# Attention stage of a four-layer graph network: table rows worked in parts of one, one and two tiles, block maxima behind the joins, scores split by a bit mask

## The chip, the cores and the metric

The kernel runs on one core of a Trainium2 chip. The metric is the device time of one execution in microseconds (us), the median of the runs. TensorE (PE, with its weight loads PEld), VectorE (DVE, here Vector), ScalarE (ACT), GpSimd (POOL) and SyncE (SP) each work their own list of instructions in order and wait for each other by semaphores. POOL and SP issue DMA transfers.

## The reference

Four message-passing layers over 50,000 nodes and 25,000 edges run one after the other. The change touches the third one's attention: for every edge there are eight scores (one for each head), and messages are summed at the target node with softmax weights over all edges with this target.

```
a = einsum('ehk,hk->eh', smooth_leaky(alpha), alpha_dot)
amax = segment_max(a, edge_dst, num_segments=n)
a = exp(a - amax[edge_dst])
a = a / (segment_sum(a, edge_dst, num_segments=n)[edge_dst] + 1e-12)
ns = segment_sum(vs * a[..., None], edge_dst, num_segments=n)
nv = segment_sum(vv * a[..., None, None], edge_dst, num_segments=n)
```

## The kernel before

`attention_phase` works 49 blocks of 512 edges. A block is four tiles of 128 edges, one edge to a partition. A table in DRAM (`agg`) holds for every target node the weighted sums so far (168 numbers), and for each of the eight heads the largest score so far: 176 numbers a row. For each block the stage finds the largest score per target inside the block, weighs and sums the block's messages per target, fetches the targets' rows from the table, brings both to a common maximum, adds them and sends the rows back. As the next block may have the same targets, its rows are fetched only when all rows of the block before have been written.

The order is written out by hand. Each engine has a list of (lag, step) for `long_pipeline`; in round m it works its steps in the order of the list, each for block m - lag. So one round holds steps of several blocks, and a step waits for all that stands ahead of it in its engine's list. The rounds run from 0 to 57. The lists stand at the end of each engine's part of the function. The steps that matter here, with their lines:

- On Vector: `rise(g)` for half g of a block's table rows (two tiles each): the new maximum (L1908) and the `gap` of the old maximum and of the block's to it (L1910), after the half's rows have been fetched. `join(g)`: the old sums times their share into `kept` (L1923), the block's sums times theirs into `part` (L1924), their sum into `new` (L1926), after ScalarE has made `share`. `largest(t)`: for tile t the maximum over 128 columns for each head out of PSUM (`top`, L1870). `once` (L1879) keeps each target's maximum for one edge alone. `biggest` (L1885 to L1893) works out each edge's target maximum. `weighted` (L1899) multiplies the messages by their weights. `split` (L1853 to L1863) splits the scores into three bfloat16 pieces that add up to them, in seven operations.
- On ScalarE: `copied` (L1938) copies the transposed pieces out of PSUM, and waits for PE's transposes. `shares(g)` (L1973) takes the exponential of the gap. `summed` (L1965) copies the block's sums out of PSUM. `weights` (L1960), `equal` (L1954) and `masks` (L1944, L1949) make the weights and the masks of equal targets.
- On PE: `turn_rows` (L1989) transposes the pieces of the scores. `spread(t)` (L2002, L2004) writes the scores of the tile's block into `pm`, which has two PSUM buffers for four tiles; spread 2 therefore waits for maximum 0, spread 3 for maximum 1. `add_up` (L2025) sums the messages per target, `across` (L2016) brings the maxima together across tiles.
- On POOL: `fetch` issues four indirect reads (L1824, one for each tile) when every send of the block before has landed. `send` issues four indirect writes (L1830), two behind each join.
- On SP: the plain loads (scores, indices, values) and the row copy of the transposed scores.

The lists:

```
Vector: (6, biggest), (7, weighted), (4, largest(0)), (9, rise(0)), (4, largest(1)), (9, join(0)),
        (9, rise(1)), (4, largest(2)), (9, join(1)), (4, largest(3)), (4, once), (1, split)
ScalarE: (8, summed), (2, copied), (6, weights), (9, shares(0)), (9, shares(1)), (4, equal), (3, masks)
PE: (2, turn_rows), (4, spread(0)), (4, spread(1)), (4, spread(2)), (7, add_up), (4, spread(3)), (5, across)
POOL: (9, fetch), (9, send)
SP: (3, to_row), (0, load), (2, load_first), (5, load_late), (6, load_cidx)
```

Of the kernel before, what the change touches and what calls it, by code (L numbers as in the profile page):

```python
# [16 lines left out]
BF16 = mybir.dt.bfloat16  # L17
I32 = mybir.dt.int32
U32 = mybir.dt.uint32
ALU = mybir.AluOpType  # L20
# [1668 lines left out]
def attention_phase(nc, dram, table, wt):  # L1689
# [6 lines left out]
    with ExitStack() as ctx:  # L1696
# [8 lines left out]
        first = each(R, sb, "first", [P, T])  # L1705
        cidx = each(R, sb, "cidx", [P, T], U32)
        three = each(2, sb, "three", [P, T, 3, H])
        piece = sb("piece", [P, 2, T, H], BF16)
        rest = sb("rest", [P, 2, T, H])
        attT = each(2, sb, "attT", [3 * H, B], BF16)  # L1710
        ones = sb("ones", [P, P], BF16)
        one = sb("one", [P, 1])
# [42 lines left out]
        msg_ok = sem("msg_ok")  # L1755
        c_ps = sem("c_ps")
        sum_ok = sem("sum_ok")
        old_in = each(2, sem, "old_in")
        nm_ok = sem("nm_ok")
        gap_ok = sem("gap_ok")  # L1760
        share_ok = sem("share_ok")
# [5 lines left out]
        def fence(eng):  # L1767

            eng.sem_inc(turn, 1)

        def by_head(a):
            return a.rearrange("p t (h k) -> p t h k", h=H)

# [5 lines left out]
        @block.sync  # L1779
        def _(sp):  # L1780
            def load(i, r, k, parts):
                sp.wait_ge(split_ok, due(7 * (i - 3)))
                fence(sp)
                sp.wait_ge(far_ok, due(T * (i - 3)))
                fence(sp)
                sp.dma_start(att[r][:], dram["val"][bass.ds(i, 1), :, :, 160:168].rearrange("a p t c -> (a p) t c")).then_inc(loaded[r], 16)
                sp.dma_start(tidx[r][:], dram["dst_t"][bass.ds(i, 1)].rearrange("a p t -> (a p) t")).then_inc(loaded[r], 16)
                sp.dma_start(trow[r][:], dram["dst_r"][bass.ds(i, 1)].broadcast_to([P, B])).then_inc(loaded[r], 16)

            def load_late(i, r, k, parts):  # L1790
                sp.wait_ge(msg_ok, due(i - 3))
                fence(sp)
                sp.dma_start(val[r][:], dram["val"][bass.ds(i, 1)].rearrange("a p t c -> (a p) t c")).then_inc(late[r], 16)

            def load_first(i, r, k, parts):
                sp.wait_ge(lone_ok, due(i - 3))
                fence(sp)
                sp.dma_start(first[r][:], dram["first"][bass.ds(i, 1)].rearrange("a p t -> (a p) t")).then_inc(first_in[r], 16)

            def load_cidx(i, r, k, parts):  # L1800
                sp.wait_ge(sent, due(16 * T * (i - 3)))
                fence(sp)
                sp.dma_start(cidx[r][:], dram["cidx"][bass.ds(i, 1)].rearrange("a p t -> (a p) t")).then_inc(cidx_in[r], 16)

            def to_row(i, r, k, parts):
                u = r % 2
                sp.wait_ge(attT_ok, i + 1)
                fence(sp)
                sp.wait_ge(m_ps, due(T * (i - 1)))
                fence(sp)  # L1810
                sp.dma_start(arow[u][0:3], attT[u][:]).then_inc(row_in[u], 16)

            sp.wait_ge(blank, 8)
            long_pipeline(sp, ((3, to_row), (0, load), (2, load_first), (5, load_late), (6, load_cidx)))

        @block.gpsimd
        def _(pool):
            def fetch(i, r, k, parts):
                pool.wait_ge(cidx_in[r], 16 * (k + 1))
                fence(pool)  # L1820
                pool.wait_ge(sent, 16 * T * i)
                fence(pool)
                for t in range(T):
                    pool.indirect_dma_start(old[r][:, t, 0:W], None, table, bass.IndirectOffsetOnAxis(ap=cidx[r][:, t:t + 1], axis=0)).then_inc(old_in[t // 2], 16)  # L1824

            def send(i, r, k, parts):
                for t in range(T):
                    pool.wait_ge(new_ok, 2 * i + t // 2 + 1)
                    fence(pool)
                    pool.indirect_dma_start(table, bass.IndirectOffsetOnAxis(ap=cidx[r][:, t:t + 1], axis=0), new[r % 2][:, t, :], None).then_inc(sent, 16)  # L1830

            long_pipeline(pool, ((9, fetch), (9, send)))
            pool.wait_ge(sent, 16 * T * NB)

        @block.vector
        def _(v):
# [2 lines left out]
                v.memset(top[u][:, :, H:H + 1], 1.0).then_inc(blank, 1)  # L1839
            v.memset(ones[:], 0.0).then_inc(blank, 1)  # L1840
            v.memset(one[:], 1.0).then_inc(blank, 1)
            v.wait_ge(blank, 6)
# [4 lines left out]
            def split(i, r, k, parts):  # L1847

                u = r % 2
                v.wait_ge(loaded[r], 48 * (k + 1))  # L1850
                v.wait_ge(split_ok, 7 * i)
                v.wait_ge(turned, due(i - 1))
                v.tensor_copy(piece[:, 0], att[r][:]).then_inc(split_ok, 1)  # L1853
                v.wait_ge(split_ok, 7 * i + 1)
                v.tensor_tensor(rest[:, 0], att[r][:], piece[:, 0], ALU.subtract).then_inc(split_ok, 1)
                v.wait_ge(split_ok, 7 * i + 2)
                v.tensor_copy(piece[:, 1], rest[:, 0]).then_inc(split_ok, 1)
                v.tensor_copy(three[u][:, :, 0, :], piece[:, 0]).then_inc(split_ok, 1)
                v.wait_ge(split_ok, 7 * i + 4)
                v.tensor_tensor(rest[:, 1], rest[:, 0], piece[:, 1], ALU.subtract).then_inc(split_ok, 1)  # L1860
                v.tensor_copy(three[u][:, :, 1, :], piece[:, 1]).then_inc(split_ok, 1)
                v.wait_ge(split_ok, 7 * i + 6)
                v.tensor_copy(three[u][:, :, 2, :], rest[:, 1]).then_inc(split_ok, 1)  # L1863

            def largest(t):
                def f(i, r, k, parts):
# [32 lines left out]
                v.tensor_tensor(m[:, :, :, 0:K], by_head(val[r][:, :, 0:160]), m[:, :, :, K:K + 1].to_broadcast([P, T, H, K]), ALU.mult).then_inc(msg_ok, 1)  # L1899

            def rise(g):
                q = slice(2 * g, 2 * g + 2)

                def f(i, r, k, parts):
                    u = r % 2
                    v.wait_ge(old_in[g], 32 * (i + 1))
                    v.wait_ge(sent, due(16 * T * (i - 1)))
                    v.tensor_tensor(new[u][:, q, S:W], old[r][:, q, S:W], old[r][:, q, W:W + H], ALU.max).then_inc(nm_ok, 1)  # L1908
                    v.wait_ge(nm_ok, 2 * i + g + 1)
                    v.tensor_tensor(gap[:, q], old[r][:, q, S:W + H].rearrange("p t (j h) -> p t j h", j=2),  # L1910
                                    new[u][:, q, S:W].unsqueeze(2).to_broadcast([P, 2, 2, H]), ALU.subtract).then_inc(gap_ok, 1)
                return f

            def join(g):
                q = slice(2 * g, 2 * g + 2)

                def f(i, r, k, parts):
                    u = r % 2
                    n = 2 * i + g
                    v.wait_ge(share_ok, n + 1)  # L1920
                    v.wait_ge(sum_ok, i + 1)
                    v.wait_ge(new_ok, due(n - 1))
                    v.tensor_tensor(by_head(kept[:, q]), by_head(old[r][:, q, 0:S]), share[:, q, 0].unsqueeze(3).to_broadcast([P, 2, H, K + 1]), ALU.mult).then_inc(part_ok, 1)  # L1923
                    v.tensor_tensor(by_head(part[:, q]), by_head(sums[u][:, q]), share[:, q, 1].unsqueeze(3).to_broadcast([P, 2, H, K + 1]), ALU.mult).then_inc(part_ok, 1)  # L1924
                    v.wait_ge(part_ok, 2 * n + 2)
                    v.tensor_tensor(new[u][:, q, 0:S], kept[:, q], part[:, q], ALU.add).then_inc(new_ok, 1)  # L1926
                return f

            long_pipeline(v, ((6, biggest), (7, weighted), (4, largest(0)), (9, rise(0)), (4, largest(1)), (9, join(0)),
                              (9, rise(1)), (4, largest(2)), (9, join(1)), (4, largest(3)), (4, once), (1, split)))  # L1930

        @block.scalar
        def _(a):
# [27 lines left out]

            def summed(i, r, k, parts):
                a.wait_ge(c_ps, i + 1)
                a.wait_ge(new_ok, due(2 * (i - 1)))
                a.activation(sums[r % 2][:], pc[:, :, 0:S], ACT.Copy).then_inc(sum_ok, 1)  # L1965

            def shares(g):
                q = slice(2 * g, 2 * g + 2)

                def f(i, r, k, parts):  # L1970
                    a.wait_ge(gap_ok, 2 * i + g + 1)
                    a.wait_ge(new_ok, due(2 * i + g - 1))
# [3 lines left out]
            a.wait_ge(blank, 8)  # L1976
            long_pipeline(a, ((8, summed), (2, copied), (6, weights), (9, shares(0)), (9, shares(1)), (4, equal), (3, masks)))

        @block.tensor
        def _(pe):  # L1980
            pe.wait_ge(diag_ok, 1)
            pe.wait_ge(blank, 8)

            def turn_rows(i, r, k, parts):
                pe.wait_ge(split_ok, 7 * (i + 1))
                pe.wait_ge(attT_ok, i)
                fence(pe)
                for t in range(T):
# [826 lines left out]
```

## Time and profile before

| | us |
|---|---|
| median of 3 runs | 6019.58 (6019.22 to 6022.17) |
| span of the profiled execution, first to last instruction | 6011.6 |
| median less span | 8.0 |
| PE / DVE / ACT / POOL busy in the span | 5215.6 / 4268.3 / 3126.1 / 3985.2 |
| first fetch of the attention stage's table rows / start of its last send | 3185.5 / 3963.5 |

The attention stage is about an eighth of the span. A timeline row is: start in the span, time taken, engine, line, operation, result <- operands, shapes, count; in brackets how long the engine had been idle before it and what ended that. A matmul row of several instructions gives the time from the first one's start to the last one's end, and a following one may start before this end. The granted clock is the share of TensorE's full clock, 0.50 (1.2 GHz) or 1.00 (2.4 GHz). Matmul ends are modelled, so starts are compared with starts.

### The profile page before, as it was taken

Reading aid. Unit: us, or ns where it says so; the run is one execution under the profiler, and the core shown is the slowest. Engines: PE = TensorE matmul, PEld = TensorE weight load, DVE = VectorE, ACT = ScalarE, POOL = GpSimd, SP = SyncE. Lnnn points to the kernel's source line nnn. Section 1 sums busy time; section 2 is a strip of 40 time slices with the busy share of each in tenths; the row PEclk is TensorE's granted clock in tenths of the full one; section 3 lists DMA queues with packets and bytes.
Section 4 is the critical chain, followed back from the end, with each engine's and each line's share of the span. In section 5 each row is a group of like instructions: output and inputs, shape, how many; then the busy total and the mean of one; then the engine's idle time right before and its main releaser. Section 6 shows DMA issues by size and latency. Waiting matters only on the chain. (4 is left out here: it accounts for less than half of the span.)

```text
span 6011.6 us, 127002 instructions
## 1 busy us (share of the span) xinstructions
PE 5215.6 (87%) x29532; PEld 4036.3 (67%) x29580; DVE 4268.3 (71%) x14437; ACT 3126.1 (52%) x6748; POOL 3985.2 (66%) x4641
## 2 busy tenths in 40 slices
PE   8898976667999799699988888859999989999677
PEld 6555656664666599577666665648888867777676
DVE  3577757884454488688876777648888877777688
ACT  5333326663444366444444344337777754444688
POOL 8687876775888688776633555556666658887454
PEclk9799989997999899899997777779999989999899
DMA  8577776664666566454533333223333325454676
GB/s 318 138 123 118 120 107 221 215 198 103 128 132 132 148 229 228 133 163 156 163 134 80 90 91 87 80 78 111 109 109 112 112 88 85 86 87 71 221 255 214
DMA packets 547953, 836.99 MB, mean 139 GB/s; under 512 B 200220, under 2 KB 298612, under 8 KB 544436
## 3 DMA queue, kind: packets, MB, share of 16 engines
q1 hardware_dynamic: 397235, 666.91, 35.3%
q0 software_dynamic: 150528, 167.91, 16.7%
q8 instruction: 75, 1.23, 0.1%
q14 instruction: 115, 0.93, 0.1%
HBM read 464.00 MB, written 369.33 MB: 139 GB/s over the span
## 5 line engine op out<-in xcount | busy, mean ns | idle before, releaser
L1164 POOL DMA_INDIRECT xg<-x,gidx x588 | 608.8, 1035 | 245.1 <-issue 171.1
L340 POOL DMA_INDIRECT agg<-summed,cidx x392 | 633.5, 1616 | 206.9 <-issue 111.5
L423 DVE TENSOR_TENSOR pr<-pf,ws 128x512 f32<-128x512 f32 x196 | 135.4, 691 | 467.0 <-PE pf L510 368.7
L1339 ACT ACTIVATE ob<-po 128x416 f32<-128x416 f32 (+1 forms) x392 | 197.7, 504 | 353.8 <-PE po L1416 182.9
L1175 POOL DMA_INDIRECT agg<-summed,cidx x196 | 316.9, 1617 | 77.6 <-issue 57.3
L1824 POOL DMA_INDIRECT old_a<-agg,cidx_a x196 | 188.2, 960 | 262.0 <-DMA agg<-new_a,cidx_a 109.9
L1830 POOL DMA_INDIRECT agg<-new_a,cidx_a x196 | 194.1, 990 | 239.8 <-DVE new_a L1926 182.6
L539 PEld LDWEIGHTS pc<-ob,same 128*128 128x128 f32 x1960 | 273.8, 191 | 81.3 <-issue 81.3
L645 PE MATMUL pk_n<-wsb,xta_n 128*128 128x160 f32 x784 | 193.9, 330 | 130.7 <-DVE y_n L701 130.7
L1402 PE MATMUL ph<-esT,wsb 128*128 128x512 f32 x588 | 304.0, 599 | 2.6 <-DMA trow<-in_src_r 2.6
L539 PE MATMUL pc<-ob,same 128*128 128x161 f32 x1960 | 297.1, 306 | 5.5 <-ACT summed L477 5.5
L1870 DVE TENSOR_REDUCE top_a<-pm_a 128x8 f32<-128x1024 f32 x196 | 238.7, 1219 | 61.4 <-PE pm_a L2004 61.1
L517 PE MATMUL ph<-hs,wsb 64*128 64x512 f32 x392 | 234.8, 681 | 48.9 <-ACT ws L464 46.5
L1273 DVE TENSOR_TENSOR pr<-pf,ws 128x512 f32<-128x512 f32 (+1 forms) x245 | 168.4, 687 | 152.6 <-PE pf L1390 83.9
L2116 PE MATMUL pk_n<-wsb,xta_n 128*128 128x192 f32 x784 | 211.1, 351 | 74.1 <-ACT xtb_n L2131 74.1
L1325 ACT ACTIVATE ws<-ph 128x512 f32<-128x512 f32 x294 | 176.9, 602 | 172.2 <-PE ph L1402 168.6
L471 ACT ACTIVATE ob<-po 128x386 f32<-128x386 f32 x196 | 96.6, 493 | 325.6 <-PE po L527 322.2
L2565 POOL TENSOR_TENSOR rsa_n<-var_n,wsb 128x8 f32<-128x8 f32 x98 | 160.4, 1637 | 152.8 <-DVE var_n L2498 152.8
L325 POOL DMA_INDIRECT xg<-in_x,gidx x196 | 201.9, 1030 | 62.8 <-issue 60.4
L510 PE MATMUL pf<-ts,wsb 128*128 128x512 f32 x392 | 236.0, 686 | 2.9 <-ACT ts L450 2.8
L325 POOL DMA_INDIRECT xg<-x,gidx x196 | 195.3, 996 | 64.3 <-issue 60.4
L1973 ACT ACTIVATE share_a<-gap_a 128x32 f32<-128x32 f32 x98 | 22.5, 229 | 398.5 <-DVE gap_a L1910 398.5
(368 smaller groups left out, 18014.8 us busy)
## 6 DMA issues: line engine op xcount, KB each, us to landing
ar_n<-agg SPq DMA_DIRECT2D x194, 322.0 KB
agg<-zero SPq DMA_DIRECT2D x50, 768.0 KB
ar_n<-agg SPq DMA_DIRECT2D x97, 384.0 KB
agg<-zero SPq DMA_DIRECT2D x50, 704.0 KB
ar_n<-agg SPq DMA_DIRECT2D x97, 352.0 KB
agg<-zero_h SPq DMA_DIRECT2D x25, 1288.0 KB, 5.4
agg<-zero SPq DMA_DIRECT2D x50, 644.0 KB
x<-xn_n SPq DMA_DIRECT2D x97, 324.0 KB, 2.7
```

The costliest lines, as they stand in the source:

```text
L325: pool.indirect_dma_start(xg[r][:, t, :], None, x, bass.IndirectOffsetOnAxis(ap=gidx[r][:, t:t + 1], axis=0)).then_inc(gathered[r], 16)
L340: pool.indirect_dma_start(agg, bass.IndirectOffsetOnAxis(ap=cidx[r][:, t:t + 1], axis=0), summed[u][:, t, :], None, compute_op=ALU.add).th ...
L510: pe.matmul(pf[:], wt(f"f{g + 1}_{l}"), ts[r % 2][:, g, :], start=True, stop=True).then_inc(f_ps, 1)
L517: pe.matmul(ph[:], wt(f"w{g + 1}_{l}"), hs[NH - 1][:], start=True, stop=True).then_inc(w_ps, 1)
L539: last = pe.matmul(pc[:, t, 0:W], same[u][:, s, t * P:(t + 1) * P], ob[u][:, s, 32:32 + W], start=(s == t), stop=(s == T - 1))
L1164: pool.indirect_dma_start(xg[s][r][:, t, 0:XR], None, x, bass.IndirectOffsetOnAxis(ap=gidx[s][r][:, t:t + 1], axis=0)).then_inc(gathered[r ...
L1175: pool.indirect_dma_start(agg, bass.IndirectOffsetOnAxis(ap=cidx[r][:, t:t + 1], axis=0), summed[u][:, t, :], None, compute_op=ALU.add).th ...
L1339: a.activation(ob[u][:, t, :], po[:, t % 2, 0:TW], ACT.Copy).then_inc(ob_ok, 1)
L1402: pe.matmul(ph[:, (r + g) % 2 if l == 2 else 0], wt(f"w{g + 1}_{l}"), esT[r][:], start=True, stop=True).then_inc(w_ps, 1)
L1830: pool.indirect_dma_start(table, bass.IndirectOffsetOnAxis(ap=cidx[r][:, t:t + 1], axis=0), new[r % 2][:, t, :], None).then_inc(sent, 16)
L1870: v.tensor_reduce(top[u][:, t, 0:H], pm[t % 2][:], AX.X, ALU.max).then_inc(top_ok, 1)
L2116: pe.matmul(pk[u][:, t, 0:192], xta[u][:, t * P:(t + 1) * P], wt("na_3"), start=True, stop=False)
```

## The change

The table rows of a block are worked in three parts, tile 0, tile 1, and tiles 2 and 3, in place of two halves; each part has its own rise, share, join and fetch semaphore, and the sends of tiles 0 and 1 each wait for their own join. In Vector's list all rises and joins come first, and the four maxima come last. `once` works one block further back, ahead of the last join. In ScalarE's list `copied` comes first, then the three shares, then `summed`; `weights` comes last. PE's, POOL's and SP's lists keep their order. The split takes the upper 16 bits of a score by a bitwise AND with a constant tile in place of rounding to bfloat16, in four operations. The waits that count these semaphores are changed to match; these lines are left out of the diff below.

```
+        PARTS = (slice(0, 1), slice(1, 2), slice(2, T))
...
-                    pool.indirect_dma_start(old[r][:, t, 0:W], None, table, bass.IndirectOffsetOnAxis(ap=cidx[r][:, t:t + 1], axis=0)).then_inc(old_in[t // 2], 16)
+                    pool.indirect_dma_start(old[r][:, t, 0:W], None, table, bass.IndirectOffsetOnAxis(ap=cidx[r][:, t:t + 1], axis=0)).then_inc(old_in[min(t, 2)], 16)
...
-                    pool.wait_ge(new_ok, 2 * i + t // 2 + 1)
+                    pool.wait_ge(new_ok, 3 * i + min(t, 2) + 1)
...
+            v.memset(high[:], -65536).then_inc(blank, 1)
...
-                v.tensor_copy(piece[:, 0], att[r][:]).then_inc(split_ok, 1)
-                v.wait_ge(split_ok, 7 * i + 1)
-                v.tensor_tensor(rest[:, 0], att[r][:], piece[:, 0], ALU.subtract).then_inc(split_ok, 1)
-                v.wait_ge(split_ok, 7 * i + 2)
-                v.tensor_copy(piece[:, 1], rest[:, 0]).then_inc(split_ok, 1)
-                v.tensor_copy(three[u][:, :, 0, :], piece[:, 0]).then_inc(split_ok, 1)
-                v.wait_ge(split_ok, 7 * i + 4)
-                v.tensor_tensor(rest[:, 1], rest[:, 0], piece[:, 1], ALU.subtract).then_inc(split_ok, 1)
-                v.tensor_copy(three[u][:, :, 1, :], piece[:, 1]).then_inc(split_ok, 1)
-                v.wait_ge(split_ok, 7 * i + 6)
-                v.tensor_copy(three[u][:, :, 2, :], rest[:, 1]).then_inc(split_ok, 1)
+                v.tensor_tensor(three[u][:, :, 0, :].bitcast(I32), att[r][:].bitcast(I32), high[:], ALU.bitwise_and).then_inc(split_ok, 1)
+                v.wait_ge(split_ok, 4 * i + 1)
+                v.tensor_tensor(rest[:], att[r][:], three[u][:, :, 0, :], ALU.subtract).then_inc(split_ok, 1)
+                v.wait_ge(split_ok, 4 * i + 2)
+                v.tensor_tensor(three[u][:, :, 1, :].bitcast(I32), rest[:].bitcast(I32), high[:], ALU.bitwise_and).then_inc(split_ok, 1)
+                v.wait_ge(split_ok, 4 * i + 3)
+                v.tensor_tensor(three[u][:, :, 2, :], rest[:], three[u][:, :, 1, :], ALU.subtract).then_inc(split_ok, 1)
...
             def rise(g):
-                q = slice(2 * g, 2 * g + 2)
+                q = PARTS[g]
+                tiles = q.stop - q.start
...
-                    v.wait_ge(old_in[g], 32 * (i + 1))
+                    v.wait_ge(old_in[g], 16 * tiles * (i + 1))
...
             def join(g):
-                q = slice(2 * g, 2 * g + 2)
+                q = PARTS[g]
+                tiles = q.stop - q.start
...
-                    v.wait_ge(new_ok, due(n - 1))
+                    v.wait_ge(new_ok, due(n - 2))
...
-            long_pipeline(v, ((6, biggest), (7, weighted), (4, largest(0)), (9, rise(0)), (4, largest(1)), (9, join(0)),
-                              (9, rise(1)), (4, largest(2)), (9, join(1)), (4, largest(3)), (4, once), (1, split)))
+            long_pipeline(v, ((9, rise(0)), (9, rise(1)), (9, join(0)), (9, join(1)), (9, rise(2)), (5, once), (9, join(2)),
+                              (1, split), (6, biggest), (7, weighted), (4, largest(0)), (4, largest(1)), (4, largest(2)), (4, largest(3))))
...
-            long_pipeline(a, ((8, summed), (2, copied), (6, weights), (9, shares(0)), (9, shares(1)), (4, equal), (3, masks)))
+            long_pipeline(a, ((2, copied), (9, shares(0)), (9, shares(1)), (9, shares(2)), (8, summed), (4, equal), (3, masks), (6, weights)))
```

## Rows read from the trace of the kernel before

**Rows 1.** Windows, 3222.30 to 3855.49: length, busy time of each engine, granted clock, DMA share, GB/s.

```profile
3222.30:3855.49 633.19, 529.72 (x2933) 391.70 (x2972) 457.80 (x1108) 261.69 (x451) 319.40 (x328) 0.78 0.33 88
```

**Rows 2.** Waits, 3225 to 3825: total, times, longest.

```profile
ACT share_a L1973 <- DVE gap_a L1910: 300.4, 77, 9.0
DVE new_a L1908 <- DMA old_a<-agg,cidx_a: 100.6, 39, 6.3
...
ACT attT_a L1938 <- PE pa_a L1989: 47.8, 39, 1.6
```

**Rows 3.** Timeline of one round, 3523 to 3539.

```profile
3523.12 0.99 POOL L1824 DMA_INDIRECT old_a<-agg,cidx_a  x1 [2.24 <-DMA agg<-new_a,cidx_a]
...
3524.41 0.96 POOL L1824 DMA_INDIRECT old_a<-agg,cidx_a  x1 [0.30 <-issue]
...
3527.32 0.18 DVE L1908 TENSOR_TENSOR new_a<-old_a 128x16 f32<-128x16 f32 x1 [2.34 <-DMA old_a<-agg,cidx_a]
...
3532.55 0.51 DVE L1926 TENSOR_TENSOR new_a<-kept_a,part_a 128x336 f32<-128x336 f32 x1
...
3535.15 0.97 POOL L1830 DMA_INDIRECT agg<-new_a,cidx_a  x1 [0.30 <-issue]
...
3538.32 0.99 POOL L1824 DMA_INDIRECT old_a<-agg,cidx_a  x1 [2.20 <-DMA agg<-new_a,cidx_a]
```

**Rows 4.** Timeline, rounds 8 and 9, where the first table row is not yet worked.

```profile
3205.98 1.23 DVE L1870 TENSOR_REDUCE top_a<-pm_a 128x8 f32<-128x1024 f32 x1 [0.77 <-PE pm_a L2004]
...
3207.37 1.06 PE L2002 MATMUL pm_a<-arow_a,ones_a 128*128 128x512 bf16 x2
...
3208.95 3.02 PE L2025 MATMUL pc_a<-msg_a,same_a 128*128 128x168 f32 x20
...
3211.80 0.59 PE L2002 MATMUL pm_a<-arow_a,ones_a 128*128 128x512 bf16 x2
...
3212.66 4.12 PE L2016 MATMUL pg_a<-lone_a,same_a 128*128 128x9 f32 x32
...
3212.93 1.22 DVE L1870 TENSOR_REDUCE top_a<-pm_a 128x8 f32<-128x1024 f32 x1 [2.49 <-PE pm_a L2004]
...
3216.63 1.01 PE L1989 MATMUL pa_a<-wsb,three_a 128*24 128x128 f32 x4
...
3217.68 0.59 ACT L1938 ACTIVATE attT_a<-pa_a 24x512 bf16<-24x512 f32 x1 [4.95 <-PE pa_a L1989]
```

**Rows 5.** Timeline, end of the stage, 3899 to 3905: a half's rise and join, then biggest and weighted.

```profile
3899.55 0.17 DVE L1908 TENSOR_TENSOR new_a<-old_a 128x16 f32<-128x16 f32 x1 [5.88 <-DMA old_a<-agg,cidx_a]
...
3899.99 0.23 ACT L1973 ACTIVATE share_a<-gap_a 128x32 f32<-128x32 f32 x1 [6.75 <-DVE gap_a L1910]
3900.25 0.51 DVE L1923 TENSOR_TENSOR kept_a<-old_a,share_a 128x336 f32<-128x336 f32 x1 [0.29 <-ACT share_a L1973]
3900.68 0.50 DVE L1924 TENSOR_TENSOR part_a<-sums_a,share_a 128x336 f32<-128x336 f32 x1
...
3901.64 0.17 DVE L1908 TENSOR_TENSOR new_a<-old_a 128x16 f32<-128x16 f32 x1
...
3903.71 0.17 DVE L1885 TENSOR_SCALAR miss_a<-pg_a 128x16 f32<-128x16 f32 x1
...
3904.76 0.82 DVE L1899 TENSOR_TENSOR msg_a<-val_a,msg_a 128x640 f32<-128x640 f32 x1
```

**Rows 6.** Groups by line and form, 3225 to 3825: count, busy us, mean ns, idle before.

```profile
L1863 DVE COPY three_a<-rest_a 128x32 f32<-128x32 f32 x39 | 12.8, 329 | 1.3
...
L1855 DVE TENSOR_TENSOR rest_a<-att_a,piece_a 128x32 f32<-128x32 f32 x39 | 7.5, 193 | 1.3
```

**Rows 7.** Timeline: `add_up` in a middle round and near the end of the stage.

```profile
3526.60 3.01 PE L2025 MATMUL pc_a<-msg_a,same_a 128*128 128x168 f32 x20
...
3919.43 5.94 PE L2025 MATMUL pc_a<-msg_a,same_a 128*128 128x168 f32 x20 [9.26 <-ACT sums_a L1965]
```

**Rows 8.** Windows over these two bursts; columns as in rows 1.

```profile
3526.40:3533.00 6.60, 6.60 (x51) 6.15 (x50) 5.54 (x13) 2.61 (x5) 2.76 (x4) 1.00 0.17 49
...
3919.50:3925.30 5.80, 5.80 (x20) 5.43 (x20) 0.00 (x0) 0.00 (x0) 2.93 (x3) 0.50 0.14 47
```

More of the change, by code:

```diff
@@ L1707, in attention_phase @@
         three = each(2, sb, "three", [P, T, 3, H])
-        piece = sb("piece", [P, 2, T, H], BF16)
-        rest = sb("rest", [P, 2, T, H])
+        high = sb("high", [P, T, H], I32)
+        rest = sb("rest", [P, T, H])
         attT = each(2, sb, "attT", [3 * H, B], BF16)
@@ L1757, in attention_phase @@
         sum_ok = sem("sum_ok")
-        old_in = each(2, sem, "old_in")
+        old_in = each(3, sem, "old_in")
         nm_ok = sem("nm_ok")
@@ L1781, in load @@
             def load(i, r, k, parts):
-                sp.wait_ge(split_ok, due(7 * (i - 3)))
+                sp.wait_ge(split_ok, due(4 * (i - 3)))
                 fence(sp)
@@ L1811, in to_row @@
                 sp.dma_start(arow[u][0:3], attT[u][:]).then_inc(row_in[u], 16)
-            sp.wait_ge(blank, 8)
+            sp.wait_ge(blank, 9)
             long_pipeline(sp, ((3, to_row), (0, load), (2, load_first), (5, load_late), (6, load_cidx)))
@@ L1841, in _ @@
             v.memset(one[:], 1.0).then_inc(blank, 1)
-            v.wait_ge(blank, 6)
+            v.memset(high[:], -65536).then_inc(blank, 1)
+            v.wait_ge(blank, 7)
             v.memset(ones[0:3], 1.0).then_inc(blank, 1)
@@ L1850, in split @@
                 v.wait_ge(loaded[r], 48 * (k + 1))
-                v.wait_ge(split_ok, 7 * i)
+                v.wait_ge(split_ok, 4 * i)
                 v.wait_ge(turned, due(i - 1))
-                v.tensor_copy(piece[:, 0], att[r][:]).then_inc(split_ok, 1)
-                v.wait_ge(split_ok, 7 * i + 1)
-                v.tensor_tensor(rest[:, 0], att[r][:], piece[:, 0], ALU.subtract).then_inc(split_ok, 1)
-                v.wait_ge(split_ok, 7 * i + 2)
-                v.tensor_copy(piece[:, 1], rest[:, 0]).then_inc(split_ok, 1)
-                v.tensor_copy(three[u][:, :, 0, :], piece[:, 0]).then_inc(split_ok, 1)
-                v.wait_ge(split_ok, 7 * i + 4)
-                v.tensor_tensor(rest[:, 1], rest[:, 0], piece[:, 1], ALU.subtract).then_inc(split_ok, 1)
-                v.tensor_copy(three[u][:, :, 1, :], piece[:, 1]).then_inc(split_ok, 1)
-                v.wait_ge(split_ok, 7 * i + 6)
-                v.tensor_copy(three[u][:, :, 2, :], rest[:, 1]).then_inc(split_ok, 1)
+                v.tensor_tensor(three[u][:, :, 0, :].bitcast(I32), att[r][:].bitcast(I32), high[:], ALU.bitwise_and).then_inc(split_ok, 1)
[5 more added lines that the diff above has]
+                v.tensor_tensor(three[u][:, :, 2, :], rest[:], three[u][:, :, 1, :], ALU.subtract).then_inc(split_ok, 1)
             def largest(t):
@@ L1901, in rise @@
             def rise(g):
-                q = slice(2 * g, 2 * g + 2)
+                q = PARTS[g]
+                tiles = q.stop - q.start
                 def f(i, r, k, parts):
                     u = r % 2
-                    v.wait_ge(old_in[g], 32 * (i + 1))
+                    v.wait_ge(old_in[g], 16 * tiles * (i + 1))
                     v.wait_ge(sent, due(16 * T * (i - 1)))
                     v.tensor_tensor(new[u][:, q, S:W], old[r][:, q, S:W], old[r][:, q, W:W + H], ALU.max).then_inc(nm_ok, 1)
-                    v.wait_ge(nm_ok, 2 * i + g + 1)
+                    v.wait_ge(nm_ok, 3 * i + g + 1)
                     v.tensor_tensor(gap[:, q], old[r][:, q, S:W + H].rearrange("p t (j h) -> p t j h", j=2),
-                                    new[u][:, q, S:W].unsqueeze(2).to_broadcast([P, 2, 2, H]), ALU.subtract).then_inc(gap_ok, 1)
+                                    new[u][:, q, S:W].unsqueeze(2).to_broadcast([P, tiles, 2, H]), ALU.subtract).then_inc(gap_ok, 1)
                 return f
             def join(g):
-                q = slice(2 * g, 2 * g + 2)
+                q = PARTS[g]
+                tiles = q.stop - q.start
                 def f(i, r, k, parts):
                     u = r % 2
-                    n = 2 * i + g
+                    n = 3 * i + g
                     v.wait_ge(share_ok, n + 1)
                     v.wait_ge(sum_ok, i + 1)
-                    v.wait_ge(new_ok, due(n - 1))
-                    v.tensor_tensor(by_head(kept[:, q]), by_head(old[r][:, q, 0:S]), share[:, q, 0].unsqueeze(3).to_broadcast([P, 2, H, K + 1]), ALU.mult).then_inc(part_ok, 1)
-                    v.tensor_tensor(by_head(part[:, q]), by_head(sums[u][:, q]), share[:, q, 1].unsqueeze(3).to_broadcast([P, 2, H, K + 1]), ALU.mult).then_inc(part_ok, 1)
+                    v.wait_ge(new_ok, due(n - 2))
+                    v.tensor_tensor(by_head(kept[:, q]), by_head(old[r][:, q, 0:S]), share[:, q, 0].unsqueeze(3).to_broadcast([P, tiles, H, K + 1]), ALU.mult).then_inc(part_ok, 1)
+                    v.tensor_tensor(by_head(part[:, q]), by_head(sums[u][:, q]), share[:, q, 1].unsqueeze(3).to_broadcast([P, tiles, H, K + 1]), ALU.mult).then_inc(part_ok, 1)
                     v.wait_ge(part_ok, 2 * n + 2)
@@ L1963, in summed @@
                 a.wait_ge(c_ps, i + 1)
-                a.wait_ge(new_ok, due(2 * (i - 1)))
+                a.wait_ge(new_ok, due(3 * (i - 1)))
                 a.activation(sums[r % 2][:], pc[:, :, 0:S], ACT.Copy).then_inc(sum_ok, 1)
             def shares(g):
-                q = slice(2 * g, 2 * g + 2)
+                q = PARTS[g]
                 def f(i, r, k, parts):
-                    a.wait_ge(gap_ok, 2 * i + g + 1)
-                    a.wait_ge(new_ok, due(2 * i + g - 1))
+                    a.wait_ge(gap_ok, 3 * i + g + 1)
+                    a.wait_ge(new_ok, due(3 * i + g - 2))
                     a.activation(share[:, q], gap[:, q], ACT.Exp, scale=0.8).then_inc(share_ok, 1)
                 return f
-            a.wait_ge(blank, 8)
-            long_pipeline(a, ((8, summed), (2, copied), (6, weights), (9, shares(0)), (9, shares(1)), (4, equal), (3, masks)))
+            a.wait_ge(blank, 9)
+            long_pipeline(a, ((2, copied), (9, shares(0)), (9, shares(1)), (9, shares(2)), (8, summed), (4, equal), (3, masks), (6, weights)))
         @block.tensor
@@ L1981, in _ @@
             pe.wait_ge(diag_ok, 1)
-            pe.wait_ge(blank, 8)
+            pe.wait_ge(blank, 9)
             def turn_rows(i, r, k, parts):
-                pe.wait_ge(split_ok, 7 * (i + 1))
+                pe.wait_ge(split_ok, 4 * (i + 1))
                 pe.wait_ge(attT_ok, i)
```

## The prediction

> **What bounds the stage now.** I read the stretch of the attention stage first [rows 1]: from the first join of round 9 to that of round 50, 41 rounds, 633.19 us, 15.44 a round. No engine is full (PE 529.72 us, Vector 457.80, POOL 319.40), the granted clock is 0.78, so the round is a loop of waits. The list of waits [rows 2] says which: Vector waits 100.6 us for the fetched rows, 39 times, and ScalarE's share waits 300.4 us for Vector's gap, 77 times, 3.9 us each, which says that ScalarE is early there. Its wait of 47.8 us for the transposes is that of its step `copied`; keep it in mind.
>
> Then one round in order of time [rows 3]. First fetch at 3523.12, the second at 3524.41, and the first rise at 3527.32, 2.91 after the issue of the fetch that ends its half. The second join starts its sum at 3532.55 and ends it at 3533.06, the last send is issued at 3535.15, and the next round's fetch, which has to see every send landed, at 3538.32. That loop is 15.20 us: 4.20 to the rise, 5.74 through rise, maxima and joins, 2.09 to the last send, 3.17 to its landing. Two of the block maxima stand inside it, one ahead of each join.
>
> The next view is a stretch of the fill [rows 4], rounds 8 and 9, where no table row is worked yet. The order of PE's list shows: first maximum 3205.98, then spread 2 (3207.37), which needs the PSUM buffer that this maximum frees, then `add_up` (3208.95), spread 3 (3211.80), `across` (3212.66), and only then the next round's transposes (3216.63) and ScalarE's `copied` (3217.68, after 4.95 idle). The fourth maximum (3212.93) waited 2.49 us for spread 3. So the transposes of a round come 3.70 us after the fourth maximum of the round before has started.
>
> **The change, part by part.**
>
> *Table rows in three parts.* A part of two tiles goes from rise to next work in 0.70 (rise to `kept`) and 1.39 (`kept` to the next step) [rows 5]. For one tile no row shows the 168 elements; the nearest are 336 elements, 0.50 [rows 5], and 32 elements, 0.193 [rows 6]. Between them in proportion: 0.33 (0.307 over 304 elements, so 0.175 less than at 336). With the part's three operations each 0.175 shorter, a one-tile join is 1.39 - 0.53 = 0.86. Bounds 0.19 and 0.50 an operation, so 0.45 to 1.39 a join; I take 0.86, as two rows enclose it. The extra part thus costs Vector about 0.33 of join (two times 0.86 for 1.39) and one rise more a round; both are in the list below.
>
> *Maxima moved behind the joins.* The table loop gets shorter: the rise of the last part at three fetch steps of 1.29 plus 2.91, that is 6.78, `kept` 0.70 later, its three operations of 0.50 done at 8.98, last send 2.09 later, next fetch 3.17 later: 14.2 us in place of 15.2 [rows 3, 5]. The sends of the single tiles start earlier and lie beside the third part's work. If the table loop still set the round, the gain would be near 1.0 us a round.
>
> *But what is now queued behind what.* Vector works rise, rise, join, join, rise, once, join, split, biggest, weighted and then all four maxima. PE's list is as before. So spread 2, `add_up` and spread 3 start only after the first maximum, behind all joins, and `across` follows the spread 3 on which the fourth maximum hangs. The next round's transposes stand behind `across` on PE. ScalarE's new list begins with `copied`, ahead of the three shares, as before it stood ahead of two; and `copied` waits for these transposes. Before, this cost nothing, as the share's 3.9 us of waiting for the gap came after the copy [rows 2]. Now the first rise runs right behind the fourth maximum, and its share has to wait until `across`, the transposes and the copy are through. No table row can be joined before. That closes a loop over four engines. From the start of the transposes:
>
> - to the start of `copied` 1.05; `copied` 0.59 [rows 4]
> - share 0.23 and 0.03 until `kept` starts [rows 5]: 0.26
> - joins of tiles 0 and 1: 1.73
> - last rise to its `kept` 0.70, its join 1.39 [rows 5]
> - split, four operations of 32 elements, 0.193 each [rows 6] with a few hundredths between: 0.80
> - biggest 1.05, weighted 0.82 [rows 5]: 1.87
> - first maximum to the start of spread 2: 1.39 [rows 4]
>
> together 9.78. Then spread 2, `add_up`, spread 3 to the start of `across`, and from there to the next transposes 3.97 [rows 4].
>
> *The clock in that burst.* The transposes take 1.01 and a spread 1.58 [rows 4], so PE has finished spreads 0 and 1 some 4.2 us after the transposes began and then waits about 5.6 us, 9.78 less that, for the first maximum. In the rounds of before, `add_up` follows the spreads with no such wait and takes 3.01 [rows 7] at a granted clock of 1.00 [rows 8]; at the end of the stage, where PE had waited 9.26 us, it took 5.94 [rows 7] at 0.50 [rows 8]. For spread 2 I take the 1.58 to the start of `add_up`; for `add_up`, between 2.85, start to start [rows 4], and 5.94 [rows 7], the middle, 4.40, because spread 2 works ahead of it and the clock can rise inside; spread 3 0.86 [rows 4]. The burst is 6.84, its ends 4.57 (0.86 + 2.85 + 0.86, the full clock) and 9.1 (1.58 + 5.94 + 1.58, the low one).
>
> The Trainium skill, "TensorE: Matmul & The Clock Gate", section "HAM oscillation — how this bites in real kernels", tells of a kernel that waits in every tile and so starts each tile at the low clock; by it the burst would start at 1.2 GHz in every round, and the sum would lie between the forecast and the low-clock case below, with no full-clock case. The trace agrees with it at the end of the stage [rows 7, 8], and no round with a wait of 5.6 us stands in it.
>
> **Sum.** Round: 9.78 + 6.84 + 3.97 = 20.6 us. 41 rounds: 844.6 - 633.2 = +211.4. Round 9 begins its join earlier, at 3217.68 + 0.59 + 0.26 = 3218.5 in place of 3222.3 [rows 1, 4]: -3.8. Rounds 50 to 53 have no transposes; their loop is 7.88 (the list above from the joins on) + 6.84 + 0.27 + 1.22 + 0.70 = 16.9 against (3900.25 - 3855.49) / 3 = 14.9 [rows 1, 4, 5]: +6. The last five rounds are the table loop alone, about 0.3 shorter each: -1.5. Total +212. The profiled span is 6011.6; the median of the runs, 6019.58, lies 8.0 above it, which I add unchanged: 6231.6, so 6232.
>
> *Costed at nothing.* The bit mask: seven operations become four, inside the list above; an AND of 32 elements has no row, bounds below the 0.193 of a subtraction, say nothing at all, and the 0.329 of the copy that it replaces [rows 6]; two of them, so -0.4 to +0.3 us a round, 16 us either way at most. I take 0.193, the same shape and form. `once` goes to the next round, ahead of the last join; its reader `across` stands behind spread 3, ten us later. `weights` goes to the end of ScalarE's list, behind the masks; its reader `weighted` is a round away, and without that cover its 0.25 would count. `summed` lies behind the shares; its reader, the joins, is a round later. On SP `load_first` now waits for a `once` that runs a round later than before, and the loads of values and indices stand behind it; they are for three rounds on, so some 40 us of cover. POOL's sends wait for three counts, in the same order. The extra memset of 32 columns is under 0.2 us, once.
>
> **Rivals.**
>
> *The burst at the full clock.* 9.78 + 4.57 + 3.97 = 18.3; 41 rounds +118, rounds 50 to 53 and the ends -6: 6132. For it: in all middle rounds `add_up` ran at 1.00. Against: the new wait ahead of spread 2.
>
> *The burst all at the low clock.* 9.78 + 9.1 + 3.97 = 22.9; 41 rounds +306, the ends +8: 6334. For it: 5.94 in the last rounds [rows 7]. Against: PE would work over 9 us on end at the low clock, and in [rows 4] `add_up` ran at its quick pace right behind a spread 2 that still took 1.58.
>
> *The copy is not late (faster).* If `copied` is done before the first gap is there, the share costs nothing. Then the longer of two loops sets the round: the table's 14.2, and Vector with PE, 7.88 + 4.57 + 0.27 + 1.22 + 0.70 = 14.6 at the full clock. 41 x (14.6 - 15.44) = -34: 5985. It decides at one place: `copied` has to end within 0.44 us of the first rise's start, when its share could begin (3899.55 to 3899.99) [rows 5]. For it: ScalarE has waits to spare [rows 2]. Against: by [rows 4] the copy ends at 3218.27, 4.1 us after the fourth maximum ended at 3214.15, and nothing in the change makes `across` or the transposes earlier. At a mixed clock the same loop gives 16.9 and is no gain.
>
> *It does nothing to the time.* That would need both effects to cancel near 15.4 a round, between these cases.
>
> **How the numbers follow.** Forecast 0.57; full clock 0.18; low clock 0.17; the copy not late 0.05; nothing 0.03. Likeliest 6232. The range takes in the full-clock case with 30 us for joins and masks at their cheaper ends, and most of the way to the low-clock case: 6100 to 6320. Faster 0.05, within 0.2% (about 12 us, what a measurement of this kernel can tell from no change) 0.03, slower 0.92.
>
> **What would show it.** In the changed profile: Vector idle about 4 us ahead of the first `kept` of a round, ended by ScalarE's share; ScalarE's `copied` waiting for the transposes until after the first gap is done; PE idle 5 us ahead of spread 2, ended by the first maximum; POOL waiting longer for new rows and Vector hardly at all for fetched ones; a round of 18 to 23 us. The forecast is wrong if Vector again waits for the fetched rows in most rounds, if the share follows its gap at once, or if the round is under 16 us.

## The result and the profile after

The changed kernel takes 6179.76 us (median, 6171.93 to 6188.41); the kernel before, measured beside it on the same chip, 6020.88 us (6019.22 to 6031.32). The ratio on record is 1.0258 [1.0243, 1.0272]; by the two medians it is 159 us slower. The forecast was 6232 in a range from 6100 to 6320.

The profiled execution after has a span of 6178.1 us in a time of 6180.1. The spans differ by 166.5 us, where the forecast had +212.

Windows of the kernel after: the same 41 rounds as in [rows 1], then the three rounds behind them, and the parts of one burst. Columns as in rows 1: length, busy time of PE, PEld, DVE, ACT and POOL with the count of instructions, granted clock, DMA share, GB/s.

```profile
3219.05:4021.90 802.85, 546.13 (x2953) 417.36 (x2952) 459.42 (x1189) 260.54 (x493) 338.34 (x328) 0.74 0.27 70
4021.90:4066.55 44.65, 34.37 (x191) 25.63 (x189) 31.35 (x76) 15.25 (x28) 23.31 (x24) 0.83 0.25 71
...
3573.90:3579.20 5.30, 0.00 (x1) 0.03 (x2) 5.06 (x14) 5.26 (x8) 3.76 (x4) 0.77 0.16 51
3579.20:3580.80 1.60, 1.60 (x4) 0.74 (x5) 0.98 (x1) 0.00 (x0) 0.00 (x0) 0.50 0.15 56
3580.90:3582.90 2.00, 2.00 (x9) 2.00 (x8) 1.23 (x1) 0.00 (x0) 1.61 (x2) 0.50 0.13 25
3583.00:3585.00 2.00, 2.00 (x14) 1.99 (x13) 0.00 (x0) 0.00 (x0) 1.39 (x3) 0.86 0.21 57
3585.90:3589.20 3.30, 3.30 (x32) 3.30 (x30) 1.72 (x5) 0.00 (x0) 0.00 (x0) 1.00 0.20 39
```

41 rounds took 633.19 us before and take 802.85 now: 15.44 against 19.58 a round. That is +169.7; the rest of the span gives back 3 of it. Vector's and ScalarE's busy times hardly moved, so the round grew by waiting. The lower rows show the clock in one round: PE is idle for 5.3 us, in which the clock falls, works spread 2 and the first half of `add_up` at 0.50, and has the full clock when it reaches `across`.

The list of waits of the kernel after, 3219 to 4021:

```profile
ACT attT_a L1939 <- PE pa_a L1990: 441.7, 40, 11.8
POOL agg L1832 <- DVE new_a L1927: 309.4, 41, 27.3
...
PE pm_a L2003 <- DVE top_a L1869: 256.7, 41, 7.1
DVE top_a L1869 <- PE pm_a L2005: 195.8, 82, 4.6
DVE kept_a L1924 <- ACT share_a L1974: 126.7, 58, 3.3
```

Against [rows 2]: ScalarE's wait for the transposes, 47.8 us in 39 waits, has become 441.7 in 40; Vector's 100.6 us for fetched rows is no longer among the waits; in its place it waits for shares. One round in order of time, in the kernel after (the timeline; first to last row are one round, 19.65):

```profile
3569.73 0.89 PE L1990 MATMUL pa_a<-wsb,three_a 128*24 128x128 f32 x4
...
3570.65 0.59 ACT L1939 ACTIVATE attT_a<-pa_a 24x512 bf16<-24x512 f32 x1 [10.32 <-PE pa_a L1990]
...
3571.15 0.30 ACT L1974 ACTIVATE share_a<-gap_a 128x16 f32<-128x16 f32 x2
...
3571.47 0.33 DVE L1924 TENSOR_TENSOR kept_a<-old_a,share_a 128x168 f32<-128x168 f32 x1 [3.24 <-ACT share_a L1974]
...
3575.26 0.19 DVE L1856 TENSOR_TENSOR three_a<-att_a,high_a 128x32 int32<-128x32 int32 x1
...
3577.83 2.35 DVE L1869 TENSOR_REDUCE top_a<-pm_a 128x8 f32<-128x1024 f32 x2
...
3579.20 1.01 PE L2003 MATMUL pm_a<-arow_a,ones_a 128*128 128x512 bf16 x2 [5.46 <-DVE top_a L1869]
...
3580.86 4.34 PE L2026 MATMUL pc_a<-msg_a,same_a 128*128 128x168 f32 x20
...
3585.03 0.59 PE L2003 MATMUL pm_a<-arow_a,ones_a 128*128 128x512 bf16 x2
...
3585.89 3.63 PE L2017 MATMUL pg_a<-lone_a,same_a 128*128 128x9 f32 x32
3586.09 1.23 DVE L1869 TENSOR_REDUCE top_a<-pm_a 128x8 f32<-128x1024 f32 x1 [3.70 <-PE pm_a L2005]
...
3589.38 0.38 PE L1990 MATMUL pa_a<-wsb,three_a 128*24 128x128 f32 x2
```

Transposes, copy, share, joins, split, maxima, then spread 2, `add_up`, spread 3, `across` and the next transposes: each starts where the one before it lets it. `copied` waits 10.32 us for the transposes, the shares behind it start when it is through, and Vector has stood idle for 3.24.

### The profile page after: what moved, and what is told of

Its sections match the earlier page's. It is cut to its first block and busy times, and to the rows that moved or that the text cites. A ratio compares the mean times of both kernels' runs of the same rounds, so it can differ in the third digit from the quotient of the medians.

```text
span 6178.1 us, 127449 instructions
## 1 busy us (share of the span) xinstructions
PE 5222.7 (85%) x29580; PEld 4057.7 (66%) x29580; DVE 4269.6 (69%) x14536; ACT 3125.4 (51%) x6797; POOL 4007.8 (65%) x4641
## 5 line engine op out<-in xcount | busy, mean ns | idle before, releaser
L1164 POOL DMA_INDIRECT xg<-x,gidx x588 | 610.2, 1038 | 245.6 <-issue 172.1
L1832 POOL DMA_INDIRECT agg<-new_a,cidx_a x196 | 213.2, 1088 | 383.6 <-DVE new_a L1927 331.9
L2003 PE MATMUL pm_a<-arow_a,ones_a 128*128 128x512 bf16 x392 | 153.9, 484 | 271.9 <-DVE top_a L1869 270.0
L1939 ACT ACTIVATE attT_a<-pa_a 24x512 bf16<-24x512 f32 x49 | 28.7, 587 | 497.6 <-PE pa_a L1990 497.6
L2003 PEld LDWEIGHTS pm_a<-arow_a,ones_a 128*128 128x128 bf16 x392 | 39.2, 110 | 327.2 <-issue 317.2
```

The source lines that it names most:

```text
L1164: pool.indirect_dma_start(xg[s][r][:, t, 0:XR], None, x, bass.IndirectOffsetOnAxis(ap=gidx[s][r][:, t:t + 1], axis=0)).then_inc(gathered[r ...
L2003: pe.matmul(pm[t % 2][:, h:h + 4, :], ones[:], arow[u][:, h:h + 4, t * P:(t + 1) * P], start=True, stop=False)
```

## The experiments

Ratios are against the kernel before on the same chip, with a 95% interval.

**Where the loss comes from: ScalarE's order, or the maxima.** `e1` puts the copy behind the shares.

```
-            long_pipeline(a, ((2, copied), (9, shares(0)), (9, shares(1)), (9, shares(2)), (8, summed), ...
+            long_pipeline(a, ((9, shares(0)), (9, shares(1)), (9, shares(2)), (2, copied), (8, summed), ...
```

> ScalarE's list of the changed kernel with the copy of the transposed scores behind the three shares; nothing else. Theory 1 (the joins wait for the copy, which waits for PE's across and transposes): the round of 19.58 us falls to the loop of Vector and PE alone, first join to first maximum 6.6, to spread 2 1.37, burst 4.6 to 6.5, 0.2 to the fourth maximum, 1.14 and 0.7 to the next join: 14.6 to 16.5, so 41 times 3.1 to 5.0 us less than 6180: 5975 to 6053. Rival 2 (the late maxima make PE's burst serial and slow-clocked, the copy is only an onlooker): the round stays above 18.8, time 6145 or more. Rival 3 (three parts cost too much work on Vector and POOL): no change, 6170 to 6190.

Measured: 6070.4 us, 1.0079 [1.0049, 1.0109], 17.01 a round, above the 14.6 to 16.5 that theory 1 expected: from spread 2 to `across` the burst took 7.10 on average, where 4.6 to 6.5 had been put. The copy's place is thus worth 2.57 of the 4.14 us by which a round grew, but the kernel stays slower than before. The timeline of `e1` shows what is left:

```profile
3566.12 2.35 DVE L1869 TENSOR_REDUCE top_a<-pm_a 128x8 f32<-128x1024 f32 x2
...
3567.48 1.01 PE L2003 MATMUL pm_a<-arow_a,ones_a 128*128 128x512 bf16 x2 [4.07 <-DVE top_a L1869]
...
3569.14 4.76 PE L2026 MATMUL pc_a<-msg_a,same_a 128*128 128x168 f32 x20
...
3573.74 0.59 PE L2003 MATMUL pm_a<-arow_a,ones_a 128*128 128x512 bf16 x2
...
3574.80 1.22 DVE L1869 TENSOR_REDUCE top_a<-pm_a 128x8 f32<-128x1024 f32 x1 [4.19 <-PE pm_a L2005]
...
3576.43 0.50 ACT L1974 ACTIVATE share_a<-gap_a 128x16 f32<-128x16 f32 x2 [8.47 <-DVE gap_a L1910]
3576.76 0.33 DVE L1924 TENSOR_TENSOR kept_a<-old_a,share_a 128x168 f32<-128x168 f32 x1 [0.17 <-ACT share_a L1974]
```

Vector's last maximum waits 4.19 us for spread 3, behind an `add_up` that starts after a wait of PE and takes 4.76, and only then come the next joins. The joins still hang on PE, now through the fourth maximum.

`e2` leaves ScalarE's list as the change has it and moves the transposes in PE's list ahead of spread 2:

```
-            long_pipeline(pe, ((2, turn_rows), (4, spread(0)), (4, spread(1)), (4, spread(2)), (7, add_up), (4, spread(3)), (5, across)))
+            long_pipeline(pe, ((4, spread(0)), (4, spread(1)), (1, turn_rows), (4, spread(2)), (7, add_up), (4, spread(3)), (5, across)))
```

> PE's list of the changed kernel with the transposes taken one round earlier, between spread 1 and spread 2, where PE stood idle 5.5 to 6.9 us; ScalarE's list is that of the changed kernel, the copy still ahead of the shares. Theory 1: the copy finds its transposes done, the round is again 14.6 to 16.5 us, time 5975 to 6053, as with the copy behind the shares. A rival in which only ScalarE's order matters (the copy ahead of the shares costs by itself, whatever PE does): 6150 or more. Rival 3: 6170 to 6190.

Measured: 6074.44 us, 1.0085 [1.0059, 1.0111], 17.00 a round: the same as `e1`, and as much above what was expected. A copy ahead of the shares costs nothing if the transposes are early. What costs is the late producer together with the place in the list.

**The three parts and the bit mask.** `e4` keeps them and puts the maxima back between the parts, and ScalarE's list back in the old order:

```
+            long_pipeline(v, ((6, biggest), (7, weighted), (4, largest(0)), (9, rise(0)), (9, rise(1)), (4, largest(1)), (9, join(0)), (9, join(1)),
+                              (9, rise(2)), (4, largest(2)), (9, join(2)), (4, largest(3)), (4, once), (1, split)))
...
+            long_pipeline(a, ((8, summed), (2, copied), (6, weights), (9, shares(0)), (9, shares(1)), (9, shares(2)), (4, equal), (3, masks)))
```

> The changed kernel with the maxima back between the parts (biggest, weighted, maximum 0, rise 0, rise 1, maximum 1, joins 0 and 1, rise 2, maximum 2, join 2, maximum 3, once, split) and ScalarE's old order with three shares: three parts and the bit mask remain. Theory 1: the table loop sets the round again, 4.2 to the second rise, then 0.3, a maximum 1.14, two short joins 1.7, a rise 0.3, a maximum 1.14, a join 1.5, 2.1 to the last send, 3.2 to its landing: 15.6 us against 15.4, so 6021 plus 5 to 20, 6015 to 6045. Rival 3 (the parts cost the time): 6150 or more.

Measured: 6026.68 us, 1.0007 [0.9995, 1.0019], 15.69 a round. The interval leaves the extra part and the mask at most 0.2%; the loss is in the order. `e5` is the kernel before with the mask alone:

```
+                v.tensor_tensor(three[u][:, :, 0, :].bitcast(I32), att[r][:].bitcast(I32), high[:], ALU.bitwise_and).then_inc(split_ok, 1)
...
+                v.tensor_tensor(rest[:], att[r][:], three[u][:, :, 0, :], ALU.subtract).then_inc(split_ok, 1)
...
```

> The kernel before with only the bit mask in the split: four operations in place of seven, none moved. The split stands at the end of Vector's round, where the table loop does not pass; it lets PE's transposes start some 0.5 to 0.9 us earlier, which the wait for fetched rows takes up: no change, 6010 to 6030. If the transposes set the round: 41 times 0.5 to 0.9 less, 5980 to 6000. If an AND of 32-bit words is dear on Vector: over 6040.

Measured: 6031.66 us, 0.9985 [0.9976, 0.9994], within 0.2%. Its profiled round is 15.59, not shorter than before, so where the small gain sits stays open.

**The clock in the burst.** `e3` gives PE work whose result nobody reads, 16 matmuls of 512 columns, between spread 1 and spread 2 of every round:

```
+            def filler(i, r, k, parts):
...
+                    pe.matmul(pa[:], ones[:, 0:3 * H], diag[:], start=True, stop=True)
...
+            long_pipeline(pe, ((2, turn_rows), (4, spread(0)), (4, spread(1)), (2, filler), (4, spread(2)), (7, add_up), (4, spread(3)), (5, across)))
```

> The changed kernel with 16 matmuls of 512 columns whose result nobody reads, issued by PE where it stood idle between spread 1 and spread 2. If the slow start of the burst comes from the wait before it: spread 2 and add_up run at the full clock, the burst goes from about 6.5 to 4.6 us in a round, 41 times 1.9 us: about 6100, between 6080 and 6125. If the low clock in the burst comes from something else, or the burst is not on the path: 6170 to 6190, or more if the filler itself runs into spread 2.

Measured: 6168.87 us, 1.0227 [1.0196, 1.0259]; the expectation was missed, by 69 us from its 6100 and by 44 from the end of its range. Two things went wrong with the experiment. The filler also ran in the early rounds, where PE has no idle time for it: the first join of round 9 starts at 3252.2 in place of 3219.1. And in the middle rounds, 18.50 us each, it left 1.6 to 3.7 us of waiting ahead of spread 2, and `add_up` began at the full clock in 20 of the 41. `e8` repairs both: 24 matmuls, only for blocks 8 to 46.

> The filler again, 24 matmuls and only in the rounds where PE stood idle (blocks 8 to 46), so that it costs nothing in the first rounds, where PE has no idle time (33 us lost there with the first filler), and leaves less than 1 us of idle time ahead of spread 2. If the wait ahead of the burst causes its low clock: spread 2 and add_up at the full clock in nearly all of 38 rounds, 1.5 to 2 us each: 6105 to 6125. If the clock falls for another reason: 6140 or more.

Measured: 6115.52 us, 1.0128 [1.0112, 1.0143], so more work made the kernel about 78 us faster than the change alone, by the difference of the ratios. (On this chip the kernel before takes 6035.98, so the ratio says more than the microseconds.) Windows of `e8`, the 41 rounds, and then `add_up`, `across` and what follows it:

```profile
3224.16:3953.86 729.70, 697.62 (x3831) 450.15 (x3890) 459.33 (x1190) 260.61 (x493) 338.19 (x328) 0.90 0.30 77
3570.90:3573.70 2.80, 2.80 (x21) 2.79 (x20) 1.33 (x2) 0.00 (x0) 1.61 (x2) 1.00 0.10 21
3574.60:3578.00 3.40, 3.40 (x33) 3.40 (x32) 1.72 (x5) 0.00 (x0) 1.63 (x2) 1.00 0.41 91
3578.10:3581.00 2.90, 2.90 (x12) 1.29 (x12) 1.23 (x5) 0.80 (x3) 0.00 (x0) 0.54 0.76 143
```

A round is 17.80 us (729.70 / 41), and `add_up` runs at 1.00 throughout in 39 of the 41 rounds: 2.71 from its first start to its last, where it took 3.18 to 4.84 in the kernel after. So the low clock in the burst came from the wait ahead of it, and cost about 1.8 us a round.

**Can the order be made to gain.** `e6` moves the transposes as `e2` does, and `add_up` behind spread 3, so that the maxima don't wait for it; `e7` has `across` ahead of `add_up` as well.

```
+            long_pipeline(pe, ((4, spread(0)), (4, spread(1)), (1, turn_rows), (4, spread(2)), (4, spread(3)), (7, add_up), (5, across)))
```

> The changed kernel with PE's list spread 0, spread 1, transposes (one round earlier), spread 2, spread 3, add_up, across. With the copy no longer late, rounds of 17.0 us remained: Vector waits 4.2 us for spread 3, which stands behind add_up. Theory 1, second half (the late maxima close a loop through spread 2, add_up and spread 3): Vector's loop becomes 6.4 + 1.4 + 1.7 to 3.4 + 0.2 + 1.1 + 0.8 = 11.6 to 13.3, below the table loop of 14.2, which then sets the round: 41 times 4.8 to 5.4 us below 6180 and little else, 5955 to 5990, so below the kernel before. Rival (the clock: with PE at the low clock its own work is 15 to 17 us a round): 6040 to 6080. Rival (sends of single tiles slow the table): 6020 or more.

> As the kernel with add_up behind spread 3, but across ahead of add_up. Across then ends 2.9 us earlier for biggest, and add_up stands directly ahead of the next round's spread 0. If the table loop sets the round: the same as with add_up first, 5955 to 5990. If in that kernel Vector waits for across: this one is the faster by up to 20 us. If spread 0 comes too late for the first maximum: slower by up to 40.

Measured: 6035.12 us, 0.9997 [0.9988, 1.0006], and 6033.78 us, 0.9993 [0.9983, 1.0003], 15.86 and 15.98 a round. The loss is gone, but the gain that was expected (5955 to 5990) did not come, and by its time alone `e6` fits the rival that sends of single tiles slow the table. The timeline of `e6`, the end of the fetches and the next rise of the third part:

```profile
3559.99 0.95 POOL L1826 DMA_INDIRECT old_a<-agg,cidx_a  x1 [0.31 <-issue]
...
3560.53 0.37 SPq L1790 DMA_DIRECT2D trow_a<-in_dst_r  x1
...
3561.24 0.95 POOL L1826 DMA_INDIRECT old_a<-agg,cidx_a  x1 [0.30 <-issue]
...
3561.66 0.33 SPq L1795 DMA_DIRECT2D val_a<-val  x1
...
3566.10 0.17 DVE L1908 TENSOR_TENSOR new_a<-old_a 128x16 f32<-128x16 f32 x1 [2.56 <-DMA agg<-new_a,cidx_a]
```

From the last fetch to this rise it takes 4.86 us, a median of 4.4 over the rounds in which Vector waited, against the 2.91 of [rows 3]. The profile puts the end of this wait down to a send; but of the sends the rise needs only those of two blocks before, for which the fetches had waited already, so it was the fetched rows. The table loop seems to set the round again, with fetched rows that come later: SP's loads of the targets (256 KB) and the values (336 KB) are issued between and behind the fetches. `e9` tests that: it is `e6` with these loads held until the fetches of the round have landed, and with the two large ones issued first.

```
+                sp.wait_ge(old_in[2], due(32 * (i - 8)))
...
-            long_pipeline(sp, ((3, to_row), (0, load), (2, load_first), (5, load_late), (6, load_cidx)))
+            long_pipeline(sp, ((3, to_row), (0, load), (5, load_late), (2, load_first), (6, load_cidx)))
```

> The kernel with add_up behind spread 3, in which the last fetch of a round landed a median 4.4 us after its issue and Vector waited for it, while 592 KB of SP's loads (target row and values) were issued into the same microseconds. Here SP holds its loads until the round's last fetch has landed, and issues the two large ones first. Theory (the loads delay the fetched rows): last fetch to rise 2.6 to 2.9 us, round 14.2 to 14.6 in place of 15.86, ratio to the kernel before 0.988 to 0.993. Rival A (the loads only change whom they delay: the sends' landing, 3.5 to 5 us): ratio 0.996 to 1.001. Rival B (the fetches are slow by themselves when they follow the sends of single tiles): no change, 0.999 to 1.001.

Measured: 5965.36 us, 0.989 [0.9874, 0.9907]: faster than both kernels, and as the theory of the loads expected. The 41 rounds in a window of `e9`:

```profile
3223.34:3815.76 592.42, 516.13 (x2939) 377.04 (x2979) 466.29 (x1191) 263.94 (x492) 340.33 (x328) 0.83 0.36 95
```

That is 14.45 a round, and its timeline shows one:

```profile
3565.35 0.99 POOL L1828 DMA_INDIRECT old_a<-agg,cidx_a  x1 [2.22 <-DMA agg<-new_a,cidx_a]
...
3569.16 0.95 POOL L1828 DMA_INDIRECT old_a<-agg,cidx_a  x1 [0.30 <-issue]
...
3571.76 0.18 DVE L1910 TENSOR_TENSOR new_a<-old_a 128x16 f32<-128x16 f32 x1
3571.98 0.34 SPq L1790 DMA_DIRECT2D trow_a<-in_dst_r  x1
...
3574.06 0.33 SPq L1797 DMA_DIRECT2D val_a<-val  x1
...
3576.02 1.33 POOL L1834 DMA_INDIRECT agg<-new_a,cidx_a  x1 [0.31 <-issue]
...
3579.56 0.99 POOL L1828 DMA_INDIRECT old_a<-agg,cidx_a  x1 [2.21 <-DMA agg<-new_a,cidx_a]
```

The loads now start behind the third part's rise and lie beside the sends; the last fetch to its rise has a median of 2.62 us. The sends of the single tiles are there as in `e6`: in the two rounds shown the first one starts 2.50 us after the last fetch here and 2.32 there, so they are not what held the fetched rows up. `e10` holds the loads in the same way in the kernel before, to see what is owed to that alone.

> The kernel before with SP's loads held in the same way until the last fetch of the round has landed. There the second fetch reached the first rise 2.9 to 3.1 us after its issue, against 2.6 to 2.7 where nothing else ran: at most 0.4 us a round to gain, 16 us, ratio 0.997; if the held loads delay the sends or the masks instead, 1.000 to 1.005. It tells whether holding the loads is a gain of its own or only mends what the new order collided with.

Measured: 6015.17 us, 0.9982 [0.9973, 0.9991], 15.20 a round. Held loads alone are worth 0.2%; the other nine tenths of a per cent need the rest of `e9`: the changed kernel with the transposes early and `add_up` late.

## Why the prediction was right in its direction and too high in its size

**The loop** is as the prediction put it: maxima behind all joins, spread 2 to `across` behind the maxima, transposes behind `across`, copy behind transposes, shares behind the copy. Vector's idle time ahead of the first `kept` is 3.0 us on average, where the prediction had about 4. `e1` and `e2` each break it at one place, and either takes the same 2.6 us off a round. What the forecast did not separate is that the late maxima close a loop of their own, 17.0 at the clock that these waits leave. Only its rival of the copy that is not late has that loop: 16.9 at a mixed clock, called no gain, beside the 14.6 on which its 5985 rested. With the copy out of the way the kernel took 6070, and `e6` breaks this second loop.

**The sum** was too large by 1.0 us a round, 42 us over 41 rounds, and by 6 more behind them.

- *`across` to the next transposes, 3.97 [rows 4]*: 3.49 measured in every round, 20 us over the stage. In [rows 4] the clock fell inside `across`, 0.88 on average:

```profile
3212.66:3216.60 3.94, 3.94 (x33) 3.94 (x32) 2.43 (x9) 0.07 (x1) 0.00 (x0) 0.88 0.16 27
```

In the kernel after it keeps 1.00, and the 32 matmuls take 3.63 in place of 4.12.
- *The list to spread 2, 9.78*: 9.32 on average (9.07 to 9.60), 19 us. Most of it is the first term, transposes to copy: 0.74 on average (0.63 to 0.98) for 1.05. The transposes of [rows 4] ran at 0.50; in most rounds of the kernel after they ran at 1.00 and took 0.60 for 1.01. First join to first maximum took 6.42 for 6.49. The one-tile operation, put at 0.33 between two rows, is 0.33; the AND, put at a subtraction's 0.193, is 0.19. In these two terms durations were taken from rows of the right operation at another clock.
- *The burst, 6.84*: 6.77 on average, 3 us. `add_up` took 3.32 to 4.98 to the start of spread 3, 4.25 on average, for the middle value of 4.40; spread 2 took 1.66 for 1.58. That the middle came so near is partly luck: it was chosen between a fast row and a slow one, and no row had the clock rise inside `add_up`. The rule of the Trainium skill that the prediction weighed ("TensorE: Matmul & The Clock Gate", section "HAM oscillation — how this bites in real kernels") agrees with the trace: `add_up` began at 0.50 in every middle round, so the full-clock rival fell; the low-clock one fell too, as the clock rose inside `add_up`.
- *Rounds 50 to 53, forecast +6*: 44.65 in place of 44.76. With no more transposes to wait for, the joins start ahead of PE: spread 0 starts 0.97 us before the first join in round 50 and 1.43 us behind it in the next two. So the wait ahead of spread 2 shrinks, 4.57, 3.62 and 2.09 us, and `add_up` takes 4.63, 3.40 and 2.85 to the start of spread 3. The prediction had put its burst of 6.84 in all three.
- *Round 9 and the last five rounds*: -3.25 for -3.8, and -1.5 as forecast. Behind the last block's first join the kernel after takes 1.7 us longer, which the prediction does not have.
- *The 8.0 us around the span*: 2.0 after (6180.1 less 6178.1), and 2.1 in `e4` (6023.8 less 6021.7). By these, some 6 of the 8.0 were the distance of a short profiled execution from the median, and adding them unchanged put the time that much too high.

**The other costs put at nothing** held: no new wait shows for `once`, `weights`, `summed` or the loads in the kernel after. The loads did matter as soon as the round was short enough, in `e6`.

## What to carry to other kernels

Before a step is moved in one engine's list, write down for each engine what then stands behind what, and follow it around until it closes; a copy that costs nothing today may do so only because its producer is early. Take durations of matmuls from rows at the clock that the new order will leave: the same transposes took 1.01 at 0.50 and 0.60 at 1.00 here. Where a repaired order gives no gain, look at what now runs at the same time, as here the loads beside the fetches.

## What the runs showed of the hardware that was not expected

In `e8` PE has hardly a gap, 697.62 us busy of 729.70, and in 34 of the 41 rounds its clock still falls, between 2.4 us ahead of the end of `across` and 1.0 us behind it. In the round shown it is 1.00 all through the 32 matmuls of 9 columns of `across`, which follow `add_up` at once, and 0.54 in the 2.9 us behind them. In these 34 rounds PE was idle for less than 0.1 us between the start of spread 2 and the fall, so here the clock fell without a wait ahead of it; why, these runs do not show. The last fetch of a round, 128 rows, reached its rise 2.62 us after its issue (median) in `e9`, where the loads are held, and 4.4 in `e6`, over the rounds in which Vector waited for it, beside 592 KB of loads from another queue.
